# A wide cross-attention whose key scale moves from VectorE into ScalarE's exponential

## What was changed

VectorE's pass `scale_s` is taken out of the program. ScalarE's `exps` now reads the scores of `pc` itself: for each of the 16 heads one activation of 128 partitions x 64 columns, with the key's root of that head as its scale by partition and the mask as its bias by partition; the result goes to `st`. What released `pc` was the end of `scale_s`; now it is the end of the sixteenth activation. ScalarE waits for its own `yk_root` once for each four sequences and for the reader of the `st` buffer two sequences back.

```diff
--- before.py
+++ after.py
@@ -802,7 +802,7 @@
                         pe.wait_ge(lat_placed.sem, lat_placed.at(m, 1))
                         pe.wait_ge(cn_kept.sem, cn_kept.at(m, 1))
                     if p == 0 and c == 1:
-                        pe.wait_ge(ys_scaled.sem, ys_scaled.at(m, 4))
+                        pe.wait_ge(yp_ready.sem, yp_ready.at(m, 4))
                     if p >= 2:
                         pe.wait_ge(yk_kept.sem, yk_kept.at(m, NP * c + p - 1))
                     pe.matmul((pb, pc)[c][:, 512 * (p % 2):512 * (p % 2) + 512], w("yk", P * p, P * p + P),
@@ -844,7 +844,7 @@
                         pe.wait_ge(yq_a.sem, yq_a.at(m, TILES))
                         pe.wait_ge(yq_v.sem, yq_v.at(m, TILES))
                     else:
-                        pe.wait_ge(ys_scaled.sem, ys_scaled.at(m, b))
+                        pe.wait_ge(yp_ready.sem, yp_ready.at(m, b))
                     at = P * (b % 4)
                     for p in range(NP):
                         for e in range(2):
@@ -1325,9 +1325,17 @@
                 def exps(b):
                     if b == 0:
                         act.wait_ge(x4b_ready.sem, x4b_ready.at(m, 1))
-                    act.wait_ge(ys_scaled.sem, ys_scaled.at(m, b + 1))
-                    act.activation(st[:, b % 2, :], st[:, b % 2, :], ACT.Exp,
-                                   bias=mbl[:, b:b + 1]).then_inc(yp_ready.sem, 1)
+                    if b % 4 == 0:
+                        act.wait_ge(yk_root.sem, yk_root.at(m, b // 4 + 1))
+                    act.wait_ge(ys_made.sem, ys_made.at(m, b + 1))
+                    if b >= 2:
+                        act.wait_ge(yz_made.sem, yz_made.at(m, b - 1))
+                    for e in range(2):
+                        for p in range(NP):
+                            col = 512 * e + S * p
+                            last = act.activation(st[:, b % 2, col:col + S], pc[:, col:col + S], ACT.Exp,
+                                                  bias=mbl[:, b:b + 1], scale=rk[:, b % 4, 2 * p + e:2 * p + e + 1])
+                    last.then_inc(yp_ready.sem, 1)
 
                 def keep_z(b):
 
@@ -1945,16 +1953,6 @@
                             pd[:, :].rearrange("p (b r n) -> p b r n", b=4, n=32)[:, :, :, 2 * part:2 * part + 2],
                             1.0 / DH, 1e-16, ALU.mult, ALU.max)
                     last.then_inc(yk_mean.sem, 1)
-                    dve.wait_ge(yk_root.sem, yk_root.at(m, c + 1))
-
-                def scale_s(b):
-                    dve.wait_ge(ys_made.sem, ys_made.at(m, b + 1))
-                    if b >= 2:
-                        dve.wait_ge(yz_made.sem, yz_made.at(m, b - 1))
-                    by_half = rk[:, b % 4, :].rearrange("p (a e) -> p e a", e=2).unsqueeze(3).broadcast_to([P, 2, NP, S])
-                    dve.tensor_tensor(st[:, b % 2, :].rearrange("p (e a n) -> p e a n", e=2, n=S),
-                                      pc[:, :].rearrange("p (e a n) -> p e a n", e=2, n=S), by_half,
-                                      ALU.mult).then_inc(ys_scaled.sem, 1)
 
                 def norm_z(b):
                     dve.wait_ge(yz_made.sem, yz_made.at(m, b + 1))
@@ -2049,12 +2047,9 @@
                     norm_apply(n, x3, res, mvx, rstdx, x3_rstd, x3_ready)
                 if m is not None:
                     key_mean(0)
-                    scale_s(0)
                 if f is not None:
                     sum_bias()
                 for i in range(1, 5):
-                    if m is not None and i < 4:
-                        scale_s(i)
                     if n is not None and i == 3:
                         shift_1()
                     if m is not None:
@@ -2075,14 +2070,11 @@
                     sum_x4()
                 if m is not None:
                     key_mean(1)
-                    scale_s(4)
                 if f is not None:
                     mix(6)
                 if n is not None:
                     make_x4()
                 for i in range(1, 5):
-                    if m is not None and i < 4:
-                        scale_s(4 + i)
                     if n is not None and i == 1:
                         norm_apply(n, nrm, x4, mvx, rstdx, ln_rstd, ln_ready)
                     if m is not None:
```

## The computation

```python
kv = jnp.concatenate([xn @ Wkv, ln @ Wkv], axis=1)      # 128 keys a sequence
qn = rmsnorm(q, qn_g) * scale
kn = rmsnorm(k, kn_g)
sim = jnp.einsum('bhid,bhjd->bhij', qn, kn)
sim = jnp.where(padded_mask[:, None, None, :], sim, max_neg)
attn = jax.nn.softmax(sim.astype(jnp.float32), axis=-1)
out = jnp.einsum('bhij,bhjd->bhid', attn, v)
return out.reshape(b, m, h * d) @ Wout + bout
```

## The kernel as it stood

| what | before |
|---|---|
| median time | 2649.81 us |
| profiled execution: time / span | 2655.46 / 2653.7 us |
| TensorE (PE) busy | 2443.6 us, 92% |
| VectorE (DVE) busy | 1840.2 us, 69% |
| ScalarE (ACT) busy | 1350.5 us, 51% |
| GpSimd (POOL) busy | 558.7 us, 21% |
| chain that ended last | PE 62%, DVE 30%, ACT 6%, issue 2% |
| mean granted clock of TensorE | 0.979 of full speed |

### Profiler output for the unedited kernel

One profiled execution on the slowest core, in us unless ns is written; L12 is line 12 of the kernel. 1 busy time (PEld: TensorE's weight loads), 2 busy tenths in 40 slices (PEclk: granted clock), 3 DMA queues, 4 the chain that ended last, 5 costly groups with the idle time before them and its releaser, 6 DMA issues.

```text
span 2653.7 us, 74534 instructions
## 1 busy us (share of the span) xinstructions
PE 2443.6 (92%) x32626; PEld 1574.6 (59%) x32626; DVE 1840.2 (69%) x4237; ACT 1350.5 (51%) x2355; POOL 558.7 (21%) x504
## 2 busy tenths in 40 slices
PE   7999999999999975999999999999999999999997
PEld 4666666666666653565565565565565565565564
DVE  4877888887887874566676676676676676676655
ACT  3545555555555542655555555555555555555552
POOL 1232222222233232112112112112112012012010
PEclk9999999999999985999999999999999999999998
DMA  2000000000000000000000000000000000000000
GB/s 74 10 14 10 10 10 10 10 10 10 14 10 14 6 34 21 6 2 10 2 10 9 2 10 9 2 10 9 2 9 10 2 10 9 2 10 10 2 6 9
DMA packets 29267, 28.23 MB, mean 11 GB/s; under 512 B 1288, under 2 KB 26128, under 8 KB 28560
## 3 DMA queue, kind: packets, MB, share of 16 engines
q1 hardware_dynamic: 28944, 23.47, 2.9%
HBM read 19.27 MB, written 4.19 MB: 9 GB/s over the span
## 4 chain that ended last, share of the span: by engine, by line
PE 62%; DVE 30%; ACT 6%; issue 2%; POOL 0%; DMA 0%; SPq 0%; DVEq 0%; POOLq 0%; ACTq 0%
PE pa L835 6%; PE pb L870 5%; PE pa L889 4%; PE pc L808 4%; PE pe L930 4%; PE pc L855 3%; PE pd L881 3%; PE pd L499 3%; PE pa L432 3%; PE pc L436 2%; PE pb L525 2%; PE pc L471 2%; PE pa L450 2%; PE pc L788 2%; DVE small L1870 2%; DVE st L1937 2%
## 5 line engine op out<-in xcount | busy, mean ns | idle before, releaser
L1590 POOL TENSOR_TENSOR sq<-kt 128x512 f32<-128x512 f32 x128 | 133.2, 1040 | 682.8 <-ACT kt L1308 508.2
L835 PE MATMUL pa<-wts,vblk 128*128 128x512 f32 x512 | 245.8, 602 | 0.0
L1497 POOL TENSOR_TENSOR va<-va,small 128x1024 f32<-128x1024 f32 x64 | 121.7, 1902 | 576.4 <-DVE small L1675 576.4
L1955 DVE TENSOR_TENSOR st<-pc,small 128x1024 f32<-128x1024 f32 x128 | 155.7, 1217 | 83.6 <-PE pc L855 69.2
L1329 ACT ACTIVATE st<-st,small 128x1024 f32<-128x1024 f32 x128 | 146.7, 1146 | 117.6 <-DVE st L1955 117.6
L2010 DVE SCALAR_TENSOR_TENSOR y<-pe,small,y 128x128 f32<-128x128 f32 x420 | 147.2, 350 | 72.2 <-PE pe L930 59.4
L855 PEld LDWEIGHTS pc<-qt,kt 64*64 64x64 f32 x8192 | 131.1, 134 | 73.7 <-issue 46.5
L870 PE MATMUL pb<-va,st 128*64 128x65 f32 x4096 | 151.6, 225 | 11.8 <-DVE sq L1966 11.4
L835 PEld LDWEIGHTS pa<-wts,vblk 128*128 128x128 f32 x512 | 91.7, 190 | 118.8 <-issue 103.3
L1323 ACT ACTIVATE va<-pa 128x1024 f32<-128x1024 f32 x128 | 129.8, 1014 | 58.6 <-PE pa L835 58.6
L870 PEld LDWEIGHTS pb<-va,st 128*64 128x64 f32 x4096 | 134.2, 137 | 41.2 <-issue 18.9
(11 more groups left out here) (355 smaller groups left out, 5301.3 us busy)
## 6 DMA issues: line engine op xcount, KB each, us to landing
x_in<-x SPq DMA_DIRECT2D x16, 256.0 KB, 2.9
c_in<-ctx_t SPq DMA_DIRECT2D x16, 256.0 KB, 2.7
c_in<-ctx SPq DMA_DIRECT2D x16, 256.0 KB, 3.1
out<-zx SPq DMA_DIRECT2D x15, 256.0 KB, 2.4
wts<-weights_b SPq DMA_DIRECT2D x1, 2048.0 KB
wts<-weights_a SPq DMA_DIRECT2D x1, 1032.0 KB, 6.3
wts<-weights_a SPq DMA_DIRECT2D x1, 1024.0 KB, 9.4
wts<-weights_a SPq DMA_DIRECT2D x1, 961.0 KB
```

What stands on the lines that cost most here:

```text
L835: last = pe.matmul(pa[:, 512 * h:512 * h + 512], kvt[:, b, :], w("yv", 512 * h, 512 * h + 512), start=True, stop=True)
L1955: dve.tensor_tensor(st[:, b % 2, :].rearrange("p (e a n) -> p e a n", e=2, n=S), pc[:, :].rearrange("p (e a n) -> p e a n", e=2, n=S), by_ ...
```

## Forecast, written ahead of the run

The prediction took TensorE to bound the attention stages, busy 24.40 of 25.00 us. It added 7 us in each of 32 stages, 225 us, and forecast 2885 us, between 2795 and 3005 us, without writing out the full sum.

## Measured

New time over old: 1.0775, so slower.

The changed kernel takes 2854.61 us (2852.81 to 2861.05, 4 runs) against 2650.25 us of the kernel before on the same chip: a ratio of 1.0775, 95% interval 1.0756 to 1.0794, or 204 us more.

The account below looks back on a forecast made before the run.

Parts of the forecast that it names:

- The fixed part of an activation: ScalarE's split exponential: 0.32 us for each of sixteen 64-column activations, 5.2 us a tile instead of 1.15.
- The period: Attention stages: 5.2 us plus 1.5 to 3 us, 7.4 us a tile on average; 7 us more in each of 32 stages.
- the score tile held until the last activation: Attention stages: pc, the only score tile, is held 5.2 us instead of 1.2 before the next scores.
- ScalarE's own queue: Attention stages: ScalarE's exponential goes from 1.15 to 5.2 us a tile, with copies of values or layer-four tiles between.
- The ceiling of 512 us: All 128 score tiles: 4 us more each, if all of it lay on the path; TensorE's other work hides part.
- The clock: TensorE in attention stages: waits may lower its clock; likeliest adds little, 100 us more if it fell in every stage.
- The way to a faster kernel: Attention stages: sixteen overlapping exponentials take about 1.2 us, saving some 40 us in all, kernel 2610 us; chance of faster 0.03.

## Looking back

### Why the prediction was right, and where its sizes were off

The main cause of the loss is that the exponential, cut into sixteen activations of 64 columns, fills ScalarE: 4.83 us a tile instead of 1.15, so that ScalarE is busy 26.50 of an attention stage's 29.75 us (12.15 of 23.24 us before), and TensorE, whose order is fixed, waits for it. With the sixteen activations put into the kernel before, VectorE's scaling and the early release of the score tile kept, the kernel took 2984 us against 2652 us; with one activation in place of sixteen in the changed kernel (the key's root left out) it took 2636 us.

- **The fixed part of an activation.** The prediction added up 0.32 us from start to start and 5.2 us a tile from rows of other shapes. Measured: one takes 441 ns from its own start to its end, but sixteen end after 4.83 us, (4.83 - 0.44) / 15 = 0.293 us from start to start. The estimate was 0.37 us a tile too high, 47 us if all of it lay on the path. The Trainium skill (ScalarE: Activation LUTs, section "What ACT_TABLE_LOAD costs") states 186 ns + 0.833 ns a column with immediate scale and bias, about 93 ns more for each operand by partition, and an overlap of about 93 ns from one to the next: an estimate of 425 ns, and 332 ns from start to start. Where the sixteen activations read SBUF, in the kernel before with its exponential split, the trace agrees (429 ns, and (5.40 - 0.43) / 15 = 0.331 us); where they read PSUM, as in the changed kernel, the overlap was 148 ns, and the measurement decides.
- **The period.** It was put at 7.4 us a tile and 7 us more a stage. In one pass of the trace after, the tiles' exponentials start 8.68, 7.60 and 6.12 us apart in the first stage and 6.95, 6.71 and 7.22 us in the second, 7.2 us on average, and the stages grew by 6.5 and 6.9 us. Between two tiles' exponentials lay 2.4 us on average, within the 1.5 to 3 us forecast. This carried the forecast: the terms written out make 2650 + 225 = 2875 us, and the 10 us more of 2885 us are not itemised.
- **What makes the period.** The prediction named two things at once, the score tile held until the last activation and ScalarE's own queue. Only the second is needed. In the changed kernel ScalarE waits only 14.3 us in all for scores before its exponentials, so an earlier release could have spared it little there. With the tile released early again and the sixteen activations kept, TensorE's wait left the scores (3.3 us) and came up at the product with the values (180.8 us). With TensorE's scores made to wait for the exponential in the kernel before, a hold of 2.6 us with no instruction changed, the kernel lost 6 us. The ceiling of 512 us, for the case that every added microsecond lay on the path, was far off, as the prediction itself said that TensorE's other work hides part; and what is hidden is not a fixed share: with eight activations a tile, two heads under one key root, the loss was 19 us, not half of 204. What a hold of 4.8 us without ScalarE's load would cost was not tried.
- **The clock.** The prediction left it at "little", or 100 us if it fell in every stage. TensorE is busy 1511.95 us in the second half of the program (1050 to 2807 us) against 1470.83 us before (1050 to 2610 us), with nearly the same matmuls (17679 and 17663). These 41 us are a fifth of the loss, if all of it lay on the path. The mean granted clock there fell from 1.00 to 0.97; after one wait of 3.73 us for the exponential it was 0.51, the lower of its two levels (1.2 GHz), for 5.90 us. This term, put too low, and the tile, put too long, pull in opposite directions, by 41 and 47 us at most: that they nearly cancel is luck.
- **The way to a faster kernel.** It needed sixteen exponentials to cost little more than their columns. They do not; but even with one activation the gain was 16 us, not the 40 us that a saved VectorE pass at each stage's start was priced at. The first of a pass's two stages took 23.24 us with and without that pass, as TensorE was busy for 23.17 us of it either way; only the second became shorter, by 1.02 us.

### What to carry to other kernels

A scale that changes every 64 columns could be moved into the activation here only by cutting it into pieces, and the fixed part is paid for each piece: sixteen pieces took 4.83 us, one of all columns, without the scale, 1.11 us. Before moving work to an engine, compare what it adds with the time that the engine has free in the stage that bounds the kernel: ScalarE had 23.24 - 12.15 = 11.09 us. Eight pieces a tile added 6.96 us to a stage and lost 19 us in all; sixteen added 14.35 us and lost 204 us. When a wait for a buffer shows up after a change, check whether releasing it early removes the wait or only moves it to the next consumer.

### What was not expected of the hardware

- Activations of 64 columns from PSUM to SBUF lasted longer from start to end than those in place in SBUF (441 against 429 ns) and still followed each other faster (0.293 against 0.331 us from start to start).
- A wait of 3.73 us in front of a score tile was followed by 5.90 us at a granted clock of 0.51, in which TensorE's matmuls took 1.7 times as long (1.99 against 1.16 us for 64 of them), although the stage's other matmuls had left it busy until the wait.
